# Second mixture-of-experts stage: four experts for one half of the tokens, then the same four for the other, with routing and norm placed between them

**Trace summary.** The page is one execution under the profiler, slowest core; times in us unless marked ns, Lnnn a source line. Parts: engine busy times, 40 slices in busy tenths (PEclk is TensorE's granted clock), DMA queues, the critical chain, the costliest instruction groups (busy, mean ns, idle before and its releaser), DMA issues.

```text
span 457.9 us, 8603 instructions
## 1 busy us (share of the span) xinstructions
PE 442.5 (97%) x2818; PEld 373.4 (82%) x2818; DVE 282.1 (62%) x534; ACT 209.5 (46%) x389; POOL 177.4 (39%) x173
## 2 busy tenths in 40 slices
PE   8999999999999999999989998997999999999997
PEld 4778888888888897677768986875888888888886
DVE  5646765565555588967876687554545555555546
ACT  4673434334344324353466666744433434434432
POOL 5225522222233125688787694421222222212210
PEclk9999999999999999999999999998999999999999
DMA  8315442345543110000002231420624324334202
GB/s 265 109 51 162 106 138 103 81 152 155 198 144 98 48 45 3 1 1 2 2 0 87 73 96 36 127 73 3 181 84 149 92 81 148 92 88 141 93 24 93
DMA packets 46667, 41.49 MB, mean 91 GB/s; under 512 B 4320, under 2 KB 37360, under 8 KB 46640
## 3 DMA queue, kind: packets, MB, share of 16 engines
q1 hardware_dynamic: 46336, 40.92, 29.8%
q10 hardware_dynamic: 304, 0.21, 0.2%
HBM read 39.94 MB, written 1.18 MB: 90 GB/s over the span
## 4 chain that ended last, share of the span: by engine, by line
PE 78%; DVE 11%; POOL 3%; issue 3%; ACT 3%; DMA 1%; DVEq 0%; POOLq 0%; ACTq 0%; SPq 0%
PE ps L455 25%; PE ps L457 24%; PE ps L459 24%; DVE y L1166 2%; PE ps L465 1%; POOL f L1622 1%; DVE stats L1156 1%; DVE att L1412 1%; PE ps L769 1%; DMA raw_gu<-in_fc_w 1%; PE ps L800 1%; DVE hid L1248 1%; DVE hT_lo L1257 1%; DVE yT_lo L1181 1%; DVE hT_lo L1326 1%
## 5 line engine op out<-in xcount | busy, mean ns | idle before, releaser
L455 PE MATMUL ps<-yT_hi,gu_hi 128*128 128x512 f32 (+1 forms) x308 | 122.8, 399 | 0.0
L457 PE MATMUL ps<-yT_hi,gu_lo 128*128 128x512 f32 (+1 forms) x308 | 121.8, 395 | 0.0
L459 PE MATMUL ps<-yT_lo,gu_hi 128*128 128x512 f32 (+1 forms) x308 | 121.8, 395 | 0.0
L1257 DVE TENSOR_TENSOR hT_lo<-hid,hT_hi 128x512 fp32r<-128x512 f32 x71 | 64.8, 912 | 72.8 <-ACT hT_hi L963 72.8
L455 PE MATMUL ps<-d_hi,hT_hi 128*128 128x256 f32 x336 | 95.7, 285 | 1.4 <-DVE hT_lo L1257 1.0
L457 PE MATMUL ps<-d_hi,hT_lo 128*128 128x256 f32 x336 | 95.0, 283 | 0.0
L459 PE MATMUL ps<-d_lo,hT_hi 128*128 128x256 f32 x336 | 94.9, 283 | 0.0
L1554 POOL TENSOR_TENSOR d_lo<-raw_d,d_hi 128x256 fp32r<-128x256 f32 x50 | 41.1, 822 | 124.3 <-ACT d_hi L915 124.2
L1546 POOL TENSOR_TENSOR gu_lo<-raw_gu,gu_hi 128x512 fp32r<-128x512 f32 x34 | 44.6, 1314 | 84.9 <-ACT gu_hi L909 82.9
L1245 DVE TENSOR_TENSOR sw<-sg,bc 128x512 f32<-128x512 f32 x63 | 45.7, 725 | 42.8 <-ACT sg L942 42.8
L459 PEld LDWEIGHTS ps<-yT_lo,gu_hi 128*128 128x128 f32 x308 | 58.6, 190 | 13.3
(11 more groups left out here) (157 smaller groups left out, 544.0 us busy)
## 6 DMA issues: line engine op xcount, KB each, us to landing
bc<-comb_T SPq DMA_DIRECT2D x64, 256.0 KB, 3.5
raw_gu<-in_Wg SPq DMA_DIRECT2D x32, 128.0 KB, 2.9
raw_gu<-in_Wu SPq DMA_DIRECT2D x32, 128.0 KB, 2.9
raw_d<-in_Wd SPq DMA_DIRECT2D x32, 128.0 KB, 2.1
raw_gu<-in_fc_w SPq DMA_DIRECT2D x16, 128.0 KB, 2.6
raw_d<-in_fc_w SPq DMA_DIRECT2D x16, 128.0 KB, 2.2
x<-in_x SPq DMA_DIRECT2D x4, 256.0 KB, 3.5
cos_t<-in_cos_t SPq DMA_DIRECT2D x4, 256.0 KB, 3.9
```

The source lines that it names most:

```text
L455: nc.tensor.matmul(dst, w_hi, m_hi, start=start, stop=False, skip_group_check=True)
L457: nc.tensor.matmul(dst, w_lo, m_hi, start=False, stop=False, skip_group_check=True)
L459: last = nc.tensor.matmul(dst, w_hi, m_lo, start=False, stop=stop, skip_group_check=True)
L1257: nc.vector.tensor_tensor(hT_lo[:, j, slot], hid[:, j], hT_hi[:, j, slot].bitcast(F32), ALU.subtract).then_inc(hlo_done, 1)
```

**Starting point.**

- time, median of 3 runs: 458.72 us (458.66 to 458.81)
- profiled execution: its own time: 459.99 us
- profiled execution: span: 457.9 us
- TensorE (PE) busy: 442.5 us, 97% of the span
- DVE busy: 282.1 us, 62%
- ACT busy: 209.5 us, 46%
- POOL busy: 177.4 us, 39%
- share of PE in the chain that ended last: 78%
- moe1 begins on PE at: about 293 us from the span's start

**Computes.**

```python
# x: (2, 512, 256) = 1024 tokens of 256; 16 experts of width 128, 8 used per token, 2 shared
def ffn(h, gate_w, Wg, Wu, Wd, sWg, sWu, sWd):
    shared = silu(h @ sWg) * (h @ sWu) @ sWd
    w, idx = top_k(sigmoid(h @ gate_w.T), 8)
    w = w / (w.sum(-1, keepdims=True) + 1e-6) * 2.5
    comb = zeros((T, 16)).at[arange(T)[:, None], idx].add(w)
    g = einsum('th,ehi->eti', h, Wg)
    u = einsum('th,ehi->eti', h, Wu)
    eo = einsum('eti,eih->eth', silu(g) * u, Wd)
    return shared + einsum('eth,te->th', eo, comb)

x = x + 0.5 * ffn(layernorm(x), ...)     # "moe0"
x = x + attention_and_mlp(layernorm(x))  # retention, then an MLP of width 1024
x = x + 0.5 * ffn(layernorm(x), ...)     # "moe1", same weights as moe0
```

**Change tried.** Five things change, all in moe1 and at the end of the MLP. Units 34, 35, 36 and 37 (two shared, two routed experts) run for half 0, then the same four for half 1; from 38 on the order is as before. What `between_later` held is now laid into these eight units (`early_unit`). The transposed routing weights of half 0 are made before the last two down products of the MLP. The weights of 34 and 35 go to the separate buffers that moe0's last two experts had used, so that 36 and 37 use the usual ones, and their loads and splits are issued earlier. The hidden tiles of these units alternate between two slots. Both versions compute the same products.

```diff
+        def is_early(n, part):
+
+            return part == "moe1" and isinstance(n, int) and n < MOE + MLP + 4
...
         def held_aside(n):
-            return isinstance(n, int) and MOE - 2 <= n < MOE
+            return isinstance(n, int) and (MOE - 2 <= n < MOE or MOE + MLP <= n < MOE + MLP + 2)
...
+            if is_early(n, part):
+                return 2 * MOE + MLP + 4 * h + n - (MOE + MLP)
...
-            return unit_of(n, j, h, part) // 2 % 2 if is_late(n, part) else h
+            return unit_of(n, j, h, part) // 2 % 2 if is_late(n, part) or is_early(n, part) else h
...
-            for h in range(2):
-                for j in range(2):
-                    if between and (h, j) != (0, 0):
-                        between(2 * h + j)
-                    unit(n0 + j, j, h, "first")
-            if between:
-                between(4)
-            for pair in range(1, straight):
+            if part == "moe1":
+                for h in range(2):
+                    for i in range(4):
+                        unit(n0 + i, i % 2, h, "early")
+                straight = 2
+            else:
+                for h in range(2):
+                    for j in range(2):
+                        if between and (h, j) != (0, 0):
+                            between(2 * h + j)
+                        unit(n0 + j, j, h, "first")
+                if between:
+                    between(4)
+            for pair in range(1, straight if part == "moe0" else 1):
...
+                if m > 0:
+
+                    for j in range(2):
+                        load_weights_of_tokens(j, j, 0)
+                    for j in range(2):
+                        load_expert_down(j, j)
+                    for j in range(2):
+                        load_expert_gate_up(2 + j, j)
+                    for j in range(2):
+                        load_expert_down(2 + j, j)
+                    for j in range(2):
+                        load_weights_of_tokens(j, j, 1)
+                    for h in range(2):
+                        for j in range(2):
+                            load_weights_of_tokens(2 + j, j, h)
+                with sp.Fori(2 * m, E // 2 - (3 if m == 0 else 0)) as pair:
...
                 if u + 2 < MLP:
                     load_fc_up(u + 2)
+                else:
+                    load_shared_gate_up("moe1", u % 2)
                 load_down(MOE + u, u % 2, a["fc2_w"][u % FC * P:(u % FC + 1) * P, :])
-            shared_loads("moe1")
+            expert_gate_up("moe1", 0, 0)
+            load_shared_down("moe1", 0)
+            load_shared_down("moe1", 1)
+            expert_gate_up("moe1", 1, 1)
             routed_loads("moe1")
...
+                    if m == 0:
+                        halfway()
...
+                def early_unit(i, n, j, h):
+
+                    if h == 0:
+                        gate_up(n, j, h, part, "early", halfway=(lambda: transpose_tokens(3, 1)) if i == 2 else (lambda: None))
+                        if i > 0:
+                            down(n - 1, 1 - j, h, part)
+                        if i == 2:
+                            logits(m, 1)
+                        elif i == 3:
+                            probabilities_transposed(m, 1)
+                        return
+                    gate_up(n, j, h, part, "early")
+                    if i == 0:
+                        weights_transposed(m, 1)
+                        down(n + 3, 1, 0, part)
+                    elif i >= 2:
+                        down(n - 2, j, h, part)
...
-                def between_later(i):
-
-                    if i == 1:
-                        weights_transposed(m, 0)
-                    elif i == 2:
-                        down(n0, 0, 0, part)
-                        transpose_tokens(stage, 1)
-                        down(n0 + 1, 1, 0, part)
-                    elif i == 3:
-                        logits(m, 1)
-                    else:
-                        probabilities_transposed(m, 1)
-
-                slab_part(part, between if m == 0 else between_later)
+                slab_part(part, between if m == 0 else None)
...
+                weights_transposed(1, 0)
                 down_again(MLP - 2)
                 down_again(MLP - 1)
...
+                def early_unit(i, n, j, h, q, u):
+
+                    def hidden_head():
+                        act.wait_ge(hid_done, u + 1)
+                        act.wait_ge(down_done, q - 3)
+                        nc.scalar.activation(hT_hi[:, j, hidden_slot(n, j, h, part)], hid[:, j], ACT.Copy).then_inc(hhi_done, 1)
+
+                    if (h, i) == (0, 0):
+                        hidden_head()
+                        head_gate_up(n0 + 2, 0, part)
+                    elif (h, i) == (0, 1):
+                        head_down(n0 + 2, 0, part)
+                        head_gate_up(n0 + 3, 1, part)
+                        hidden_head()
+                    elif (h, i) == (0, 2):
+                        head_down(n0 + 3, 1, part)
+                        head_of_tokens(3 * m, 1)
+                        hidden_head()
+                    elif (h, i) == (0, 3):
+                        keep_probabilities(m, 1)
+                        hidden_head()
+                    elif (h, i) == (1, 0):
+                        keep_weights(m, 1)
+                        hidden_head()
+                    elif i >= 2:
+                        head_gate_up(n + 2, j, part)
+                        hidden_head()
+                    else:
+                        hidden_head()
+
...
+                    if place == "early" and (h, n - n0) == (0, 3):
+                        probabilities(m, 1)
...
+                if u == FC + 5:
+                    head_gate_up(MOE + MLP, 0, "moe1")
+                elif u == MLP - 1:
+                    head_gate_up(MOE + MLP + 1, 1, "moe1")
+                    keep_weights(1, 0)
                     for j in range(2):
-                        head_gate_up(MOE + MLP + j, j, "moe1")
+                        head_down(MOE + MLP + j, j, "moe1")
...
+                    if place == "early" and (h, n - n0) == (0, 1):
+                        normalise(3 * m, of_half(1), x, rstd, True)
...
+                    elif place == "early" and (h, n - n0) == (0, 2):
+                        rest_of_tokens(3 * m, 1)
+                    elif place == "early" and (h, n - n0) == (0, 3):
+                        combination(m, 1)
...
+                    if place == "early":
+                        if h == 0 and n < n0 + 2:
+                            rest_gate_up(n + 2, j, part)
+                            rest_down(n + 2, j)
+                        elif h == 1 and n >= n0 + 2:
+                            rest_gate_up(n + 2, j, part)
+                        return
...
+                    elif u == FC + 5:
+                        rest_gate_up(MOE + MLP, 0, "moe1")
+                rest_gate_up(MOE + MLP + 1, 1, "moe1")
                 for j in range(2):
-                    rest_gate_up(MOE + MLP + j, j, "moe1")
+                    rest_down(MOE + MLP + j, j)
```

More of the change, by code:

```diff
@@ L234, in last_unit_before @@
                 return n + MOE - 2 if n >= MOE + 2 else unit_of(n - 4, j, 1, "moe0")
+            if is_early(n, part):
+                return n + MOE - 4
             return unit_of(n - 2, j, 1, part)
@@ L239, in up_unit_of @@
                 return unit_of(n, j, h, part)
+            if is_early(n, part):
+                return unit_of(n, j, h, part) - MLP
             return 2 * up_count(n, part) - j + 2 * h
         def hidden_slot(n, j, h, part):
-            return unit_of(n, j, h, part) // 2 % 2 if is_late(n, part) else h
+            return unit_of(n, j, h, part) // 2 % 2 if is_late(n, part) or is_early(n, part) else h
         def old(n):
@@ L331, in load_down, with load_shared_gate_up, load_shared_down, expert_gate_up @@
                 sp.dma_start(raw_d[:, j], down_w).then_inc(wd_in[j], 16)
[L333 to L342, removed]
+            def load_shared_gate_up(part, j):
+                cols = slice(j * P, (j + 1) * P)
+                load_gate_up(PART[part][0] + j, j, a["sWg"].rearrange("(c p) i -> p c i", p=P)[:, :, cols],
+                             a["sWu"].rearrange("(c p) i -> p c i", p=P)[:, :, cols])
+            def load_shared_down(part, j):
+                load_down(PART[part][0] + j, j, a["sWd"][j * P:(j + 1) * P, :])
+            def expert_gate_up(part, e, j):
+                load_gate_up(e + (PART[part][0] + SHARED), j, a["Wg"][bass.ds(e, 1)].rearrange("o (c p) i -> p (o c) i", p=P),
+                             a["Wu"][bass.ds(e, 1)].rearrange("o (c p) i -> p (o c) i", p=P))
+            def expert_down(part, e, j):
+                load_down(e + (PART[part][0] + SHARED), j, a["Wd"][bass.ds(e, 1)].rearrange("o p d -> (o p) d"))
             def routed_loads(part):
@@ L356, in load_expert_gate_up @@
                 def load_expert_gate_up(e, j):
```

(39 more changed lines are left out.)

**Estimate beforehand.** The prediction took TensorE to set the pace through most of moe1. Gains of 1.0 + 2.4 + 1.8 = 5.2 us and 0.6 us of new waits gave 458.7 - 5.2 + 0.6, near 454.1 us, range 453.0 to 456.4.

**Outcome.** The edit saved 0.89% of the run time.

| | before | after |
|---|---|---|
| time, median | 458.69 us (458.64 to 458.81, 4 executions) | 454.19 us (453.78 to 455.17, 4 executions) |
| ratio after/before, 95% interval | | 0.9911 (0.9889 to 0.9934) |
| profiled execution: own time, span | 459.99 us, 457.9 us | 453.78 us, 451.7 us |
| TensorE busy | 442.5 us | 440.2 us |

The account below looks back on a forecast made before the run.

Parts of the forecast that it names:

- TensorE sets the pace, so its waits are gained in full: Most of moe1: TensorE is busy without a break; removing its 2.4 us and 1.0 us waits in half 1's routing gains both fully.
- Two further units of matmul work hide the routing: Start of moe1: units 36 and 37 of half 0 give norm, logits, sigmoid and top 8 each roughly a unit of cover.
- After the long wait its granted clock falls: Behind the 2.4 us wait in moe1: clock 1.00 to 0.55, nine matmuls at 0.43 instead of 0.23 us, about 1.8 us lost.
- 0.6 us of new short waits: Allowance for ScalarE table loads delaying a weighted unit, top 8 ahead of a hidden split, and extra work ending the MLP.
- Two stops of over 2 us, each with the slow clock after it, 461.9 us: Late half 1 routing weights or early weight loads stop TensorE twice, 2 x (2.4 + 1.8) us; slower had chance 0.05.

**Why the prediction was right in its total, and where one term was not.**

The forecast was 454.1 us, in 453.0 to 456.4 us; the kernel took 454.19 us (ratio to before 0.9911, 0.9889 to 0.9934). The main cause of the gain is that TensorE no longer waits for the routing and the norm of half 1 at the start of the second mixture-of-experts stage: 3.2 us of the 4.5 us. The other 1.3 us is the fall of its clock, which followed the longer of these waits in about half of the old kernel's executions and followed none in the new one's four.

**TensorE sets the pace, so its waits are gained in full: right.** Two waits of the kernel before, 2.4 us for the routing weights and 1.0 us for the split hidden tile of shared expert 35, are absent after the change, and 0.2 us of waiting is new. That is 3.2 us. The kernel before, in executions without the slow clock, takes 457.36 us (the median of 20); 457.36 - 454.19 is also 3.2 us.

**Two further units of matmul work hide the routing: right, and the margin is small.** With the logits alone put back by one unit in the new kernel, TensorE waited 0.7 and 2.0 us, the clock fell in six of ten executions, and the time was 458.29 us, level with before (ratio 0.9999, 0.9982 to 1.0016). Leaving out the top 8 of half 1 brought the old kernel to 455.18 us, from 458.57 us, and the new one only to 453.75 us, from 454.19 us. The weights are ready 0.4 us before TensorE asks for them. In the same way, with the transposes and the down product of shared expert 35 put back to their old place, TensorE waited 3.7 us and the new kernel took 458.78 us. Making the routing weights of half 0 earlier, alone, gained nothing (458.91 us against 458.57 us).

**"After the long wait its granted clock falls", about 1.8 us: the mechanism was right, but this term was mis-sized, and it was taken for a property of the kernel where it is one of some executions.** The old kernel's times lie on two levels, 20 of 48 executions between 457.1 and 457.7 us, 24 between 458.5 and 459.0 us, and 4 above. Four of its traces show the same 2.4 us wait: two, at 457.36 and 457.24 us, keep the clock at 1.00; two, at 458.66 and 459.99 us, fall to 0.50 for over 3 us, and the second of them also has a weight load that came 1.1 us late. Of the 44 executions whose mean granted clock is known, the 20 on the lower level have 0.998 to 1.000 and the 24 above it 0.992 to 0.996. In a trace the fall costs 1.7 us, near the 1.8 us of the forecast (which counted nine matmuls at 0.43 us; the trace has seven such steps and one of 0.38 us, and a few shorter operations before them were slowed too); between the two levels it is 1.3 us, and that is what it was worth here. The one fallen trace without the late load had reached the stage 0.2 and 0.3 us earlier than the two others; whether that is always so is not shown. The fall belongs in the gain because the median of before, 458.69 us, stands on the upper level. With ten unused matmuls in the wait the old kernel had ten executions out of ten between 457.19 and 457.54 us, clock at 1.00 in the trace; with the top 8 of half 1 left out, which cut the wait to 0.5 us, none of five fell.

The Trainium skill's page "TensorE: Matmul & The Clock Gate", section "What's actually happening", says of the slow matmuls at a kernel's start that their number is run-variable in one and the same kernel. The same is seen here in the middle of a kernel: two of the four traces have none behind the wait, and two have the same row of them. Such variation was not weighed in the forecast; it would have made two cases of the term.

**0.6 us of new short waits: an overestimate.** One of 0.2 us came, before the logits. The sum by measured terms is 2.4 + 1.0 + 1.3 - 0.2 = 4.5 us; forecast were 5.2 - 0.6 = 4.6 us. That the total came within 0.1 us is luck twice over: the too large clock term (by 0.5 us) and the too large allowance (by 0.4 us) took each other away, and the median of before happened to stand on the upper of its two levels. Beside the lower level the same change gains 3.2 us.

**Two stops of over 2 us, each with the slow clock after it, 461.9 us, as the way to the other side: it did not come.** The new kernel has one wait of 0.2 us there, and all four of its executions have a mean granted clock of 0.999 or 1.000. Its mechanism is real, though: with waits of 0.7 and 2.0 us put back by late logits, the clock fell in six of ten executions, which then took 458.02 to 459.41 us against 456.75 to 457.01 us for the lowest three, and with 3.7 us of waits put back by an early down product of expert 35 it fell in four of ten. The 1.8 us set on each fall, as if it always came, was too high.

What stays open: what decides in which execution the clock falls, since the wait of 2.4 us is the same in all four traces. Some executions are slower with the clock at 1.00. One such trace, of the new kernel with late logits, has the weight load of the MLP 1.1 us late; the new kernel's own slowest execution, 455.17 us, has no trace, so its delay is not known.

**What to carry to other kernels.**

Where a chain of small steps over several engines (norm, transpose, logits, sigmoid, top 8) meets a matmul engine that is otherwise full, write down when each link is ready and when TensorE asks for it; the gain here was the wait and what followed from it, and the order of the units mattered as far as it moved those two times. A single trace shows one execution: before a slow stretch of the clock goes into a sum, take two or three traces with their own times, look at the mean granted clock of every execution, and compare levels rather than one profile with a median. A few unused matmuls in a wait are a cheap test of what the clock takes.

**What the runs showed of the hardware.**

A wait of 2.4 us of TensorE, behind over 6 us in which it was busy without a break, was followed by a lower granted clock in two of four traces of one kernel, and by the mean clock in 24 of its 44 executions; where it fell, it did so about 1 us after TensorE had begun to work again, stood at 0.50 for over 3 us of full work and then came back to 1.00. A wait of 0.5 us was followed by no fall in any of five executions. Waits of 0.7 and 2.0 us, 3 us apart, left the clock at 1.00 in the one trace taken, but by the mean clock it fell in six of ten executions. Matmuls of 512 columns started 0.43 us apart at the lower level (1.2 GHz) and 0.23 us apart at the upper (2.4 GHz).

The four normalised tiles of half 1 took 2.23 us in the kernel before and 3.77 us after, the same operation on the same shapes. In the timelines, VectorE after and before:

```profile
296.85 3.77 DVE L1250 TENSOR_SCALAR y<-x,mv,rstd 128x256 f32<-128x256 f32 x4
```

```profile
297.94 2.23 DVE L1166 TENSOR_SCALAR y<-x,mv,rstd 128x256 f32<-128x256 f32 x4
```

and what GpSimd did meanwhile in the kernel after:

```profile
296.81 1.29 POOL L1629 TENSOR_TENSOR gu_lo<-raw_gu,gu_hi 128x512 fp32r<-128x512 f32 x1 [0.40 <-ACT gu_hi L965]
298.05 0.79 POOL L1637 TENSOR_TENSOR d_lo<-raw_d,d_hi 128x256 fp32r<-128x256 f32 x1
298.81 1.34 POOL L1629 TENSOR_TENSOR gu_lo<-raw_gu,gu_hi 128x512 fp32r<-128x512 f32 x1
```

GpSimd is busy without a gap under the norm up to 300.15 us, where the kernel before had only 2.0 us of such work with a gap in it. The Trainium skill's page "SBUF — State Buffer", section "SBUF: two separate sides", says that VectorE, in some of its operations, and GpSimd share one pair of ports, held for a whole instruction. The lengths fit that, but no run here took GpSimd's work away, so it is not shown. It cost TensorE no wait for these tiles in the new kernel, which asks for them 1.4 us of matmuls after unit 36's start; with the transposes put back in front of unit 36, TensorE waited 0.9 us for them.
